# Turning all first-batch attention tiles by DMA, with the third projection ahead of the mix, in a cross-attention and FFN kernel

**Trace summary.** One profiled execution on the slowest core, in us unless ns is written; L12 is line 12 of the kernel. 1 busy time (PEld: TensorE's weight loads), 2 busy tenths in 40 slices (PEclk: granted clock), 3 DMA queues, 4 the chain that ended last, 5 costly groups with the idle time before them and its releaser, 6 DMA issues.

```text
span 201.4 us, 3083 instructions
## 1 busy us (share of the span) xinstructions
PE 196.6 (98%) x1148; PEld 97.0 (48%) x1148; DVE 129.7 (64%) x304; ACT 88.8 (44%) x149; POOL 63.4 (31%) x66
## 2 busy tenths in 40 slices
PE   7999999979999999999999999999999999999995
PEld 2459774434444444454444444454444444544444
DVE  2688999889962368868852459778845692136323
ACT  4589965869800043767600053757600541044000
POOL 1499997854960031200550032100640330000000
DMA  6999985477344205589153207687011149300023
GB/s 221 302 420 289 265 337 106 87 231 146 62 129 184 104 3 104 103 255 144 24 169 143 104 0 107 119 255 148 5 41 63 24 82 106 105 0 0 3 104 104
DMA packets 36735, 26.17 MB, mean 130 GB/s; under 512 B 32240, under 2 KB 32624, under 8 KB 35440
## 3 DMA queue, kind: packets, MB, share of 16 engines
q1 hardware_dynamic: 36720, 25.98, 48.5%
HBM read 13.91 MB, written 4.19 MB: 90 GB/s over the span
## 4 chain that ended last, share of the span: by engine, by line
PE 89%; DVE 8%; ACT 1%; issue 0%
PE big L279 26%; PE big L280 26%; PE big L281 26%; PE big L486 2%; DVE wup_lo L825 1%; DVE stats L808 1%; PE big L335 1%; DVE y_hl L819 1%; DVE x L805 1%; PE big L500 1%; DVE row_max L743 1%; PE big L285 1%; DVE qk_lo L737 1%; PE big L449 1%; PE big L390 1%; PE big L451 1%
## 5 line engine op out<-in xcount | busy, mean ns | idle before, releaser
L618 ACT ACTIVATE x<-x,neg_mean 128x512 f32<-128x512 f32 x16 | 11.5, 721 | 62.2 <-DVE neg_mean L814 62.2
L995 POOL TENSOR_TENSOR rstd<-var,minus_half 128x1 f32<-128x1 f32 x16 | 12.7, 791 | 55.9 <-DVE neg_mean L814 55.7
L983 POOL TENSOR_TENSOR xT_lo<-xT_sb,xT_hi 128x1024 f16<-128x1024 f32 x8 | 16.9, 2131 | 32.8 <-ACT xT_hi L566 32.8
L869 DVE SCALAR_TENSOR_TENSOR base<-big,base 128x512 f32<-128x512 f32 (+2 forms) x18 | 11.4, 632 | 23.8 <-PE big L281 23.8
L280 PE MATMUL big<-attnT,xT_hi 128*128 128x512 f16 (+2 forms) x88 | 26.3, 314 | 0.0
L281 PE MATMUL big<-attnT,xT_lo 128*128 128x512 f16 (+2 forms) x88 | 26.3, 314 | 0.0
L279 PE MATMUL big<-attnT,xT_hi 128*128 128x512 f16 (+2 forms) x88 | 26.2, 314 | 0.0
L279 PE MATMUL big<-wdown_hi,hT_hi 128*128 128x512 f16 (+2 forms) x72 | 25.2, 355 | 0.0
L280 PE MATMUL big<-wdown_lo,hT_hi 128*128 128x512 f16 (+2 forms) x72 | 25.2, 355 | 0.0
L281 PE MATMUL big<-wdown_hi,hT_lo 128*128 128x512 f16 (+2 forms) x72 | 25.2, 355 | 0.0
L279 PE MATMUL big<-yT,wup_hi 128*128 128x512 f16 x64 | 24.3, 379 | 0.8 <-DVE wup_lo L825 0.8
(11 more groups left out here) (133 smaller groups left out, 338.2 us busy)
## 6 DMA issues: line engine op xcount, KB each, us to landing
x_sb<-in_x SPq DMA_DIRECT2D x4, 1024.0 KB, 5.2
out<-base SPq DMA_DIRECT2D x15, 256.0 KB, 2.4
xT_sb<-in_xT SPq DMA_DIRECT2D x3, 1024.0 KB, 4.9
ctx_sb<-in_ctxT SPq DMA_DIRECT2D x4, 512.0 KB, 4.8
wexpg<-in_Wexpg SPq DMA_DIRECT2D x1, 1040.0 KB, 11.9
xT_sb<-in_xT SPq DMA_DIRECT2D x2, 512.0 KB, 7.5
wup<-in_WupT SPq DMA_DIRECT2D x1, 1024.0 KB, 13.4
wdown<-in_WdownT SPq DMA_DIRECT2D x1, 1024.0 KB, 9.3
```

Source lines behind the costliest of these rows:

```text
L618: nc.scalar.activation(x2[:, t, :], x2[:, t, :], ACT.Identity, bias=neg_mean2[:, b, t:t + 1]).then_inc(x2_centred, 1)
L869: nc.vector.scalar_tensor_tensor(out=base[:, t, cols], in0=to[:, cols], scalar=1 / W_SCALE**2, in1=base[:, t, cols], op0=ALU.mult, op1=ALU ...
L983: nc.gpsimd.tensor_tensor(xT_lo[:, half, :], xT_sb[:, half, :], xT_hi[:, half, :], ALU.subtract).then_inc(xT_split, 1)
L995: nc.gpsimd.tensor_tensor(rstd2[:, b, t:t + 1], var2[:, b, t:t + 1], minus_half[:, 0:1], ALU.pow).then_inc(rstd2_ready, 1)
```

**Old kernel.**

| | before |
|---|---|
| time, median of 3 | 203.59 us (203.1 to 203.77) |
| profiled execution | 203.16 us, span 201.4 us |
| TensorE (PE) busy | 196.6 us, 98% of the span, granted clock 1.00 |
| VectorE (DVE), ScalarE (ACT), GpSimd (POOL) busy | 129.7, 88.8, 63.4 us |
| ten keep-warm products at the start (L486) | 4.45 us |
| start of the first up product of batch 0, after TensorE's longest wait past the start | 43.46 us into the span |
| share of TensorE in the chain that ended last | 89% |
| share of VectorE in that chain | 8% |

**Reference program.**

```python
def xattn(teacher_logits, teacher_features, Wq, bq, Wk, bk):
    query = einsum('bnc,dc->bnd', teacher_features, Wq) + bq
    key = einsum('bnc,dc->bnd', teacher_features, Wk) + bk
    energy = einsum('bnd,bmd->bnm', query, key)
    attention = softmax(energy, axis=-1)
    return einsum('bln,bmn->blm', teacher_logits, attention)

def ffn(x, W_up, W_down, W_gate, W_expert):
    routing_weights, _ = top_k(einsum('bsd,ed->bse', x, W_gate), 2)
    shared_out = einsum('bsd,od->bso', relu(einsum('bsd,od->bso', x, W_up)), W_down)
    rw = softmax(routing_weights, axis=-1)
    return shared_out + sum(rw, axis=-1, keepdims=True) * einsum('bsd,do->bso', x, W_expert)

x = x + xattn(layernorm(x), ctx, Wq, bq, Wk, bk)
out = x + ffn(layernorm(x), W_up, W_down, W_gate, W_expert)
```

**Modification.** All four attention tiles of batch 0 are now scaled, split into `attn` and turned by DMA, as in later batches; the TensorE transposes, their identity and the PSUM eviction of the turned tiles go. The projection of batch 2 moves ahead of the whole mix of batch 0, into the energy banks 4 and 5, and its context is cast by GpSimd instead of ScalarE. The loads are reordered: the context of batch 2 is issued ahead of x, and the expert and up weights each follow two attention transposes. One keep-warm product is dropped. The first up product does its high parts first and takes the low weight tiles one at a time, and VectorE does the fourth residual of batch 0 ahead of the low part of the third y tile. Declarations and blank lines are left out.

```diff
--- before.py
+++ after.py
...
@@ -222,6 +217,11 @@
+            def turn_first(tiles):
+                for m in tiles:
+                    sp.wait_ge(attn0_split, m + 1)
+                    sp.dma_start_transpose(attnT[:, :, m * P:(m + 1) * P], attn[:, m, :]).then_inc(attnT0_in[m], 16)
             def turn_attn(b):
@@ -248,13 +248,12 @@
             sp.dma_start(xT_sb[:, halves[1], :], xT[0][:, halves[1], :]).then_inc(xT0b_in, 16)
+            load_ctx(2)
             load_x(0)
+            turn_first((0, 1))
             sp.dma_start(wexpg[:], Wexpg).then_inc(wexp_in, 16)
-            load_ctx(2)
+            turn_first((2, 3))
             sp.dma_start(wup[:], WupT).then_inc(wup_in, 16)
-            for m in (2, 3):
-                sp.wait_ge(attn0_split, m - 1)
-                sp.dma_start_transpose(attnT[:, :, m * P:(m + 1) * P], attn[:, m, :]).then_inc(attnT0_in[m - 2], 16)
             load_ctx(3)
@@ -301,10 +300,15 @@
                 hi, lo = ctx_hi[b % 2], ctx_lo[b % 2]
-                pe.wait_ge(ctx_hi_ready, b - 1)
+                if b == 2:
+                    pe.wait_ge(ctx2_hi_ready, 1)
+                else:
+                    pe.wait_ge(ctx_hi_ready, 1)
                 for i in range(2):
-                    if b == 3:
+                    if b == 2:
+                        pe.wait_ge(exp_ready, i + 1)
+                    else:
                         pe.wait_ge(x2_ready, i + 1)
@@ -383,27 +387,38 @@
-            def turn_first(m):
-                pe.wait_ge(attn_ready, m + 1)
-                for k in range(KT):
-                    mm = pe.transpose(turned_bank(m)[:, k * P:(k + 1) * P], ex[:, m, k * P:(k + 1) * P], identity[:])
-                mm.then_inc(turned_ready, 1)
             def mix_product(t, cols):
...
+            def first_quarter(t, x, hl, ks, first=False, last=False):
+                for k in ks:
+                    pe.matmul(low(t)[:, 0:P], x[:, k, t * P:(t + 1) * P], attnT[:, hl * KT + k, 0:P],
+                              start=(first and k == 0), stop=(last and k == KT - 1))
             def mix_first():
+                pe.wait_ge(xT_hi_ready, 1)
+                pe.wait_ge(xT0b_hi_ready, 1)
                 pe.wait_ge(attnT0_in[0], 16)
-                for t in (0, 1):
-                    mix_product(t, slice(2 * P, 3 * P))
+                for t in range(LT):
+                    if t >= 2:
+                        pe.wait_ge(exp_ready, t + 1)
+                    first_quarter(t, xT_hi, 0, range(KT), first=True)
+                    first_quarter(t, xT_hi, 1, range(KT))
+                for h in range(2):
+                    pe.wait_ge(xT_split, h + 1)
+                    for t in range(LT):
+                        first_quarter(t, xT_lo, 0, range(h * 2, h * 2 + 2), last=(h == 1))
                 pe.wait_ge(attnT0_in[1], 16)
-                for t in (0, 1):
-                    mix_product(t, slice(3 * P, D)).then_inc(mix_ready, 1)
-                for t in (2, 3):
+                for t in range(LT):
+                    mix_product(t, slice(P, 2 * P))
+                pe.wait_ge(attnT0_in[2], 16)
+                mix_product(0, slice(2 * P, 3 * P))
+                pe.wait_ge(attnT0_in[3], 16)
+                mix_product(0, slice(3 * P, D)).then_inc(mix_ready, 1)
+                for t in (1, 2, 3):
                     mix_product(t, slice(2 * P, D)).then_inc(mix_ready, 1)
@@ -417,9 +432,9 @@
                     pe.wait_ge(x2_ready, b * LT + t + 1)
-                    if b == 0 and t == 0:
-                        pe.wait_ge(qk_split, 6)
+                    if b == 0 and t < 2:
+                        pe.wait_ge(qk_split, 5 + t)
                     if t == LT - 1:
@@ -455,14 +470,23 @@
-                if b == 0:
-                    pe.wait_ge(wup_split, KT)
                 for f in range(KT):
...
                     rows = slice(f * P, f * P + P)
+                    if b == 0 and f == 0:
+                        pe.wait_ge(wup_hi_ready, 1)
+                        for k in range(KT):
+                            pe.matmul(high(f)[:], wup_hi[:, k, rows], yT[:, k, :], start=(k == 0), stop=False)
+                            pe.matmul(high(f)[:], wup_hi[:, k, rows], yT[:, KT + k, :], start=False, stop=False)
+                        for k in range(KT):
+                            pe.wait_ge(wup_split, k + 1)
+                            mm = pe.matmul(high(f)[:], wup_lo[:, k, rows], yT[:, k, :], start=False, stop=(k == KT - 1))
+                        mm.then_inc(up_ready, 1)
+                        continue
                     product(high(f)[:], lambda k: wup_hi[:, k, rows], lambda k: wup_lo[:, k, rows],
@@ -486,38 +510,11 @@
             pe.wait_ge(zeros_ready, 1)
-            keep_warm(high(0), 10)
+            keep_warm(high(0), 9)
             project_first()
...
             project_second_high()
-            pe.wait_ge(constants_ready, 2)
-            turn_first(0)
             project_second_low()
-            def first_quarter(tiles, x, hl, first=False, last=False):
-                for t in tiles:
-                    for k in range(KT):
-                        pe.matmul(low(t)[:, 0:P], x[:, k, t * P:(t + 1) * P], attnT[:, hl * KT + k, 0:P],
-                                  start=(first and k == 0), stop=(last and k == KT - 1))
-            pe.wait_ge(xT_hi_ready, 1)
-            pe.wait_ge(xT0b_hi_ready, 1)
-            pe.wait_ge(turned_hi_ready, 1)
-            first_quarter((0, 1), xT_hi, 0, first=True)
-            turn_first(1)
-            pe.wait_ge(turned_split, 1)
-            first_quarter((0, 1), xT_hi, 1)
-            pe.wait_ge(exp_ready, 3)
-            first_quarter((2,), xT_hi, 0, first=True)
-            first_quarter((2,), xT_hi, 1)
-            pe.wait_ge(xT_split, 2)
-            first_quarter((0, 1, 2), xT_lo, 0, last=True)
-            pe.wait_ge(turned_split, 2)
-            mix_product(0, slice(P, 2 * P))
-            mix_product(1, slice(P, 2 * P))
-            mix_product(2, slice(P, 2 * P))
-            pe.wait_ge(exp_ready, 4)
-            mix_product(3, slice(0, 2 * P))
             project_ahead(2)
@@ -553,10 +550,7 @@
-                if b == 2:
-                    act.wait_ge(proj0_ready, 3)
-                else:
-                    act.wait_ge(proj_ready, (b - 2) * 2)
+                act.wait_ge(proj_ready, (b - 2) * 2)
                 nc.scalar.copy(ctx_hi[b % 2][:], ctx_sb[b % 2][:]).then_inc(ctx_hi_ready, 1)
@@ -581,32 +575,21 @@
                 act.wait_ge(neg_max_ready, b * KT + m + 1)
-                if b == 1 and m < 2:
-                    act.wait_ge(turned_ready, m + 1)
-                elif b == 1:
-                    act.wait_ge(attn0_split, m - 1)
+                if b == 1:
+                    act.wait_ge(attn0_split, m + 1)
                 if b >= 2:
...
-            def normalize_first(m):
-                act.wait_ge(row_inv_ready, m + 1)
-                nc.scalar.mul(ex[:, m, :], ex[:, m, :], row_inv[:, 0, m:m + 1]).then_inc(attn_ready, 1)
-            def turned_high(m):
-                act.wait_ge(turned_ready, m + 1)
-                nc.scalar.mul(attnT[:, 0:KT, m * P:(m + 1) * P], turned_bank(m)[:].rearrange("p (k c) -> p k c", k=KT),
-                              A_SCALE).then_inc(turned_hi_ready, 1)
             def attn_high_first(m):
-                act.wait_ge(row_scale0_ready, m - 1)
+                act.wait_ge(row_scale0_ready, m + 1)
                 nc.scalar.mul(attn[:, m, 0:D], ex[:, m, :], row_scale[:, 0, m:m + 1]).then_inc(attn0_hi_ready, 1)
...
                 act.wait_ge(row_scale_ready, b)
-                if b == 1 and m >= 2:
-                    act.wait_ge(attnT0_in[m - 2], 16)
+                if b == 1:
+                    act.wait_ge(attnT0_in[m], 16)
                 if b >= 2:
@@ -666,23 +649,15 @@
             nc.scalar.copy(xT_hi[:, halves[0], :], xT_sb[:, halves[0], :]).then_inc(xT_hi_ready, 1)
-            exps(0, 0)
-            normalize_first(0)
-            exps(0, 1)
-            turned_high(0)
-            normalize_first(1)
-            exps(0, 2)
-            turned_high(1)
-            attn_high_first(2)
-            exps(0, 3)
-            ctx_high(2)
-            attn_high_first(3)
+            for m in range(KT):
+                exps(0, m)
+                attn_high_first(m)
             qk_high(1)
-            weight_round(wexp_scaled, 1, wexp_hi[:, 0, :], wexp[:, 0, :], wexp_hi_ready)
-            weight_round(wexp_scaled, 2, wexp_hi[:, 1, :], wexp[:, 1, :], wexp_hi_ready)
             weight_scale(wexp_in, wexp[:, halves[1], :], wexp_b_scaled)
...
             weight_round(wexp_b_scaled, 1, wexp_hi[:, halves[1], :], wexp[:, halves[1], :], wexp_hi_ready)
+            weight_round(wexp_scaled, 1, wexp_hi[:, 0, :], wexp[:, 0, :], wexp_hi_ready)
+            weight_round(wexp_scaled, 2, wexp_hi[:, 1, :], wexp[:, 1, :], wexp_hi_ready)
             weight_scale(wexp_in, wgate, wgate_scaled)
@@ -762,16 +737,8 @@
```

(50 more changed lines are left out.)

**Forecast.** The prediction took TensorE to bound the kernel. Savings of at most 2.7 us were nearly cancelled by new waits in the mix and a later residual chain, a sum close to zero: 203.3 us, range 201.8 to 204.9.

**Effect.** Run time went up by 2.9%.

The changed kernel took 209.09 us (median of 6 runs, 207.89 to 210.92) against 203.28 us for the kernel before, measured beside it (median of 6 runs): a ratio of 1.0287, 95% interval 1.0264 to 1.031. It is 5.8 us slower, outside the predicted range. The profiled execution took 209.87 us with a span of 208.3 us and a granted clock of 1.00.

The account below looks back on a forecast made before the run.

Parts of the forecast that it names:

- What TensorE would save: TensorE up to the first up product: 1.1 us of transposes, 0.4 us keep-warm, two waits (0.8, 0.3 us); at most 2.7 us.
- the 1.5 us forecast: Work removed from TensorE: two groups of four fp32 transposes, 1.1 us, and one keep-warm product, 0.4 us.
- The premise: TensorE bounds the kernel and hardly waits; its only waits after the start, 0.8 and 0.3 us, precede the first up product.
- How late the first residual comes: GpSimd scales the later-landing expert weight before power1: first residual about 1 us later, yT tile 2 perhaps 2.9 us later.
- The prediction's adverse case: Late expert load makes power1 delay the residual chain by 2 us, TensorE idle: 205.0 us; no chance given.
- leaned to a gain: Sum close to zero, slight lean to a gain because DMA transposes should land sooner in an emptier queue; no size given.
- 1.5 us of waits: Mix: 0.5 us for the first DMA transpose, about as much for the last tile, about half a microsecond for the low quarter.

**Why the prediction was wrong.**

**The main cause.** The kernel became 5.8 us slower because the first y tile of batch 0 is made 7.0 us later, and the rest of the kernel follows it. The low part of that tile starts on VectorE at 35.76 us instead of 28.74 us; in the kernels before and after and in six variants, the span ends 172.5 to 172.9 us after that start. It is late because two loads are issued later in the DMA queue (the expert weight's at 19.19 us instead of 3.53 us, behind two attention transposes, and the fourth context's at 26.05 us instead of 21.04 us), and because the new low parts on VectorE run into GpSimd. With the expert weight's load put ahead of the transposes and the fourth context's ahead of the up weight's, the kernel took 206.55 us instead of 209.09 us; with GpSimd's instructions beside those low parts reading one input instead of two as well, 205.01 us. Of the 5.8 us, about 2.5 us thus came back with the loads and about 1.5 us with the low parts; the four runs with both loads moved spread over 2.1 us, so the split is rough.

**What TensorE would save: removed, but not seen in the time.** The prediction took about 1.1 us of transposes, 0.4 us of keep-warm and the 0.8 us wait for `wup_lo` off TensorE, because it held that TensorE bounds the kernel. The eight transposes and the keep-warm product went, and TensorE no longer waits for `wup_lo`; its modelled busy time fell by 0.6 us, from 196.6 to 196.0 us, less than the 1.5 us forecast. The premise held only in part: in the profile before, the chain that ended last runs on VectorE and ScalarE from the first residual at 25.03 us to the up product at 43.46 us. A TensorE that is done earlier only waits longer there: after the change it waited 4.2 us in the mix, 1.9 us in the projection of batch 3, and 1.0 us for the low part of h when the down product came.

**How late the first residual comes: the step that failed.** The prediction said that GpSimd would scale the expert weight ahead of the rstd, and so put the first residual about 1 us later. The order was right and the size was off: it came 4.9 us later. The load could not be issued before the second attention tile was split, at 17.9 us, and its issue stood at 19.19 us; GpSimd sat idle 5.75 us for it. With that load issued ahead of the transposes the residual came at 27.29 us, 2.6 us sooner; the other 2.3 us of the delay stayed. The prediction's adverse case named this delay as 2 us, for 205.0 us; it was right in kind and less than half the size.

**What was not in the sum: the fourth context.** Its load stands behind the last attention transpose as before, with the up weight's load now between them; it was issued at 26.05 us instead of 21.04 us and took 6.1 us to land instead of 3.8 us. ScalarE's cast of it stands in program order ahead of the first norm, and GpSimd's subtraction ahead of the second rstd, so the first y tile follows the first residual by 5.85 us instead of 3.71 us. Alone, moving this load ahead of the up weight's gained nothing (209.33 us), because the late expert weight held GpSimd; moving the expert load alone took 207.74 us, 1.35 us less and within the spread of the runs, because this one held ScalarE. Only the two together showed the price. The prediction also leaned to a gain because the transposes would land sooner in an emptier queue; they landed later, a median of 4.3 us after issue instead of 3.3 us. The Trainium skill, page "DMA: Bandwidth & Descriptors", section "Two DMAs through the same engine are not ordered", says that descriptors of one queue on one engine start in order; the trace agrees, in that the attention transpose issued right behind the 1 MB expert load took 6.1 us to land, the longest of the four, whose shortest was 3.1 us. With that load issued ahead of the transposes all four landed in 3.0 to 3.7 us.

**What was not in the sum: VectorE against GpSimd.** The prediction priced the new low parts on VectorE at no delay. They took 1.60 and 2.59 us instead of 0.75 us: VectorE's instruction with two SBUF inputs ended only 0.54 us after the GpSimd subtraction that had started 0.07 us before it. As ScalarE's and VectorE's steps for the next tile stand behind it, each delay moved all later tiles, and TensorE in the mix, where the prediction allowed 1.5 us of waits, waited 4.2 us. In the kernel whose GpSimd instructions read one input, the same low parts took 1.03 and 0.75 us. The Trainium skill, page "SBUF — State Buffer", says in the section "Who interferes with whom" that a VectorE instruction with two SBUF inputs contends with a GpSimd instruction that reads SBUF, and in the section "SBUF: two separate sides" that the one that starts first keeps the shared ports for its whole instruction. The trace agrees for GpSimd instructions with two inputs; beside GpSimd instructions with one SBUF input three of the four low parts took 0.75 us. There the measurement differs from the page and decides: in this kernel GpSimd's subtraction of two tiles held VectorE, and its product of one tile by a constant did not. As the operation changed together with the number of inputs, it is not shown which of the two matters.

**What stays open.** With the loads moved and the one-input instructions the kernel is still 1.8 us above the kernel before. Its first residual starts 1.3 us later than before, after TensorE waited 1.0 us for the first transpose and 1.0 us for `xT_lo`, and its first y tile follows 0.8 us later still, with GpSimd's subtraction of the fourth context ahead of the second rstd. The chain that ended last runs almost wholly on GpSimd there from 12 to 30 us, from the cast of the third context, which the change gave to GpSimd, to the second rstd; its one-input instructions took 1.1 us longer than the subtractions in their place, so the price of the low parts may be above 1.5 us. This is read from the trace and was not tried. How much the drop of one keep-warm product or the new order of the up product gave was not tried either.

**What to carry to other kernels.**

When a change puts a wait into an in-order queue, go through everything issued behind that wait and ask of each load which engine has its first use ahead of something urgent: a load for a later batch can hold the present one through program order. Two such delays side by side hide each other, so mend both before calling either harmless. And follow the chain that feeds TensorE as closely as TensorE's own waits: TensorE was busy for 98% of the span before the change, and yet it waited 0.8 us there for VectorE, so that the chain already ran through VectorE.

**What the runs showed of the hardware that was not expected.**

- A VectorE instruction that reads two SBUF tiles took 0.75 us alone and 1.60 and 2.59 us beside a GpSimd subtraction of two SBUF tiles; beside a GpSimd product of one tile by a constant it took 0.75 us three times and 1.03 us once.
- Cutting four GpSimd subtractions into 24 pieces of 128 columns raised their sum from 7.4 to 11.0 us.
- In the kernel with those pieces the granted clock was 0.54 from 23 to 25 us and 0.50 (1.2 of 2.4 GHz) from 25 to 30 us; it fell during a wait of TensorE of 2.5 us that ended at 24.62 us, and from 21 to 23 us TensorE had been busy 0.62 us. With only the fourth context's load moved, the clock was 0.50 from 28 to 31 us, after a wait of 1.7 us; the profile of the changed kernel kept 1.00 after a wait of 1.8 us at the same place.
- A DMA transpose of one attention tile landed 3.1 to 6.1 us after its issue, the longest right behind a 1 MB load; with that load issued earlier, 3.0 to 3.7 us.
